# Local attention stage: norm roots, rotation products and the output bias computed in another way

## The edit

- Rotation: one product of 8 heads x 2 x 64 per piece against a joint table `spin` (cosine, and sine by the position it is read from), in place of two of 128x512. The swap of halves moves into the join's reads. The table of swapped scales is gone.
- Squares: one sum per pair of pieces, 1024 columns, in place of one per piece.
- Root: in place of a fold and eight small VectorE steps per half unit, ScalarE does Relu, Ln, Exp and Square on 128x16 (`root_guess`), and VectorE one Newton step of two instructions.
- Order: `root_guess(next, 0)` follows the copies of the probabilities, `root_guess(next, 1)` the first head copy; both root and last normalisation precede the layer-norm statistics on VectorE. ScalarE's Gelu table load stands after `copy_normed`, and the other table is the one with Ln and Exp.
- Output bias: b2 is row 86 of the last chunk of W2, against a row of ones in hT; the two GpSimd products for it and `midb` are gone.

```diff
     # ScalarE
         def square(n, p):
             act.wait_ge(qk_out, PIECES[n] + p + 1)
-            need(act, root_step, NF * HALVES[n] if n and p == 0 else 0)
+            need(act, squares_summed, HALVES[n] if p == 0 else 0)
...
+        def root_guess(n, half):
+            at = HALVES[n] + half + 1
+            act.wait_ge(squares_summed, at)
+            act.activation(excess[:, half], sums[:, half], ACT.Relu, bias=lb.tiny[:, 0:1]).then_inc(excess_done, 1)
+            act.wait_ge(excess_done, at)
+            act.activation(log[:, half], excess[:, half], ACT.Ln, scale=SUM_SCALE, bias=lb.tiny[:, 1:2]).then_inc(log_done, 1)
+            act.wait_ge(log_done, at)
+            act.activation(guess[:, half], log[:, half], ACT.Exp, scale=-0.5).then_inc(guess_made, 1)
+            act.wait_ge(guess_made, at)
+            need(act, product_done, at - 2)
+            act.activation(guess2[:, half], guess[:, half], ACT.Square, scale=GUESS_SCALE).then_inc(guess_squared, 1)
...
             if both_blocks(this):
                 copy_probs(this, 1)
+            if keys(next):
+                root_guess(next, 0)
             if whole(next):
                 square(next, 3)
             if whole(this):
                 copy_attn(this, 0)
                 copy_attn(this, 1)
-            if whole(this):
-                act.preload_act_table_set("gelu_and_others")
             if keys(next):
                 keep_keys(next)
                 copy_values(next, 0)
                 copy_head(next, 0)
+            if whole(next):
+                root_guess(next, 1)
+            if keys(next):
                 copy_head(next, 1)
                 copy_values(next, 1)
             if whole(this):
                 copy_normed(this)
+                act.preload_act_table_set("gelu_and_others")
                 gelu(this)
...
     # VectorE
-            dve.tensor_tensor(by_head(kept[:, p, :]), by_head(PIECE[p][:]), table, ALU.mult)
...
-            dve.tensor_tensor(halves(turned[:, p, :]), halves(PIECE[p][:])[:, :, ::-1, :], table, ALU.mult)\
+            wide = [P, 8, 2, HD]
+            piece = by_head(PIECE[p][:]).unsqueeze(2).broadcast_to(wide)
+            table = spin[:, n % 2, CHUNKS_OF(UNITS[n])[p] // 2].unsqueeze(1).broadcast_to(wide)
+            dve.tensor_tensor(spun[:, p, :].rearrange("p (h c d) -> p h c d", h=8, c=2), piece, table, ALU.mult)\
                 .then_inc(rotated, 1)
...
+        def sum_squares(n, half):
+            dve.wait_ge(squared, PIECES[n] + 2 * half + 2)
+            pair = squares[:, 2 * half:2 * half + 2, :].rearrange("p c (h d) -> p (c h) d", d=HD)
+            dve.tensor_reduce(sums[:, half], pair, AX, ALU.add).then_inc(squares_summed, 1)
+
+        def root(n, half):
+            at = HALVES[n] + half + 1
+            dve.wait_ge(guess_squared, at)
+            dve.scalar_tensor_tensor(product[:, half], sums[:, half], TINY, guess2[:, half], ALU.max, ALU.mult)\
+                .then_inc(product_done, 1)
+            need(dve, normed, NORMS[n])
+            dve.wait_ge(product_done, at)
+            dve.scalar_tensor_tensor(factor[:, half], product[:, half], -3.0, guess[:, half], ALU.add, ALU.mult)\
+                .then_inc(root_found, 1)
...
             if keys(next):
-                rotate_cos(next, 0)
-                rotate_sin(next, 0)
+                rotate(next, 0)
                 sum_squares(next, 0)
-                rotate_cos(next, 1)
-                rotate_sin(next, 1)
+                rotate(next, 1)
+                root(next, 0)
+            if whole(next):
+                rotate(next, 2)
+                rotate(next, 3)
                 sum_squares(next, 1)
...
             if whole(this):
                 new_mid(this)
             if whole(next):
-                sum_squares(next, 3)
+                root(next, 1)
+                normalise_last(next)
             if whole(this):
                 ln_stats(this)
-            if whole(next):
-                for k in range(0, 3):
-                    root(next, 1, k)
-            if whole(this):
                 ln_rows(this)
-            if whole(next):
-                for k in range(3, 8):
-                    root(next, 1, k)
-                normalise_last(next)
...
     # GpSimd
-            pool.tensor_tensor(heads[:, p, :], kept[:, p, :], turned[:, p, :], ALU.add).then_inc(joined, 1)
+            parts = spun[:, p, :].rearrange("p (h c two d) -> p h c two d", h=8, c=2, two=2)
+            whole_head = heads[:, p, :].rearrange("p (h two d) -> p h two d", h=8, two=2)
+            pool.tensor_tensor(whole_head, parts[:, :, 0], parts[:, :, 1, ::-1, :], ALU.add).then_inc(joined, 1)
```

More of the change, by code:

```diff
@@ L41 @@
 ROWS = [128, 128, FF - 256]
+ROWS_ONE = [128, 128, FF - 256 + 1]
 KEYS = 96
@@ L636, in front_scalar @@
         act.activation(f.hT[:, e, :], EXPERT[e % 4][:, 0:WINDOW], ACT.Gelu).then_inc(f.gelu_done2, 1)
-    act.preload_act_table_set("exp_and_others")
+    act.preload_act_table_set("natural_log_exp_and_others")
     act.wait_ge(lw.small_loaded, 16 * N_SMALL)
@@ L938, in front_gpsimd @@
         root(3, t)
-ROOT_GAIN = 256.0 / 3.0
+TINY = 1e-24
+SUM_SCALE = 2.0 ** 16
+GUESS_SCALE = 2.0 ** 8
+ROOT_GAIN = 2.0 ** -7
 def local_weights(mem):
@@ L950, in local_weights @@
     lw.qk_scale = mem.sbuf("qk_scale", [P, LAYERS, 2, HD])
-    lw.qk_swapped = mem.sbuf("qk_swapped", [P, LAYERS, 2, HD])
     lw.ln_scale = mem.sbuf("ln_scale", [P, LAYERS])
@@ L954, in local_weights @@
     lw.bias1 = mem.sbuf("bias1", [P, LAYERS, 2, FC])
-    lw.bias2 = mem.sbuf("bias2", [P, LAYERS, D])
     lw.cos_t = mem.sbuf("cos_t", [P, TILES, 2, HD])
@@ L964, in local_weights @@
     return lw
-N_SMALL = 16
+N_SMALL = 13
 def load_local_tables(sp, w, lw):
@@ L973, in load_local_tables @@
         (lw.qk_scale[:, :, 1, :], w["L1_ffn_k_scale"].partition_broadcast(P)),
-        (lw.qk_swapped[:, :, 0, :], w["q_swapped"].partition_broadcast(P)),
-        (lw.qk_swapped[:, :, 1, :], w["k_swapped"].partition_broadcast(P)),
         (lw.cos_t[:], w["cos"]), (lw.sin_t[:], w["sin"]), (lw.valid[:], w["valid"]),
@@ L978, in load_local_tables @@
         (lw.ln_scale[:], w["ln_g"]), (lw.ln_shift[:], w["ln_b"]), (lw.bias1[:], w["b1"]),
-        (lw.bias2[:], w["L1_ffn_b2"].partition_broadcast(P)),
     ]
@@ L997, in load_local_weights @@
                      .rearrange("l p n -> p l n")).then_inc(lw.w2_loaded, 16)
+    sp.dma_start(lw.w2[ROWS[2]:ROWS_ONE[2], :, 2, :], w["L1_ffn_b2"].partition_broadcast(1)).then_inc(lw.w2_loaded, 16)
     sp.dma_start(lw.wqkv[:, 1, :], w["L1_ffn_Wqkv"][1]).then_inc(lw.wqkv_loaded[1], 16)
@@ L1015, in local_buffers @@
     lb.aT = shelf.put("aT", [P, PAIRS, P])
[L1016 to L1019, removed]
+    lb.sums, lb.excess, lb.log, lb.guess, lb.guess2, lb.product = (
+        shelf.put(n, [P, 2, HEADS]) for n in ("sums", "excess", "log", "guess", "guess2", "product"))
+    lb.tiny = shelf.put("tiny", [P, 2])
+    lb.factor = shelf.put("factor", [P, 2, HEADS])
+    lb.spin = shelf.put("spin", [P, 2, 2, 2, HD])
     lb.row_top = shelf.put("row_top", [P, 2, 8])
@@ L1023, in local_buffers @@
     lb.mid = shelf.put("mid", [P, 2, D])
-    lb.midb = shelf.put("midb", [P, D])
     lb.st = shelf.put("st", [P, 6])
@@ L1031, in local_buffers @@
     lb.squares = shelf.put("squares", [P, 4, 512])
-    lb.kept = shelf.put("kept", [P, 4, 512])
-    lb.turned = shelf.put("turned", [P, 4, 512])
+    lb.spun = shelf.put("spun", [P, 4, 1024])
     lb.heads = shelf.put("heads", [P, 4, 512])
-    lb.magic = mem.sbuf("magic", [P, HEADS], I32)
     lb.band16 = mem.sbuf("band16", [P, TILES, 2, SEEN], BF16)
@@ L1049, in local_stage @@
     wqkv, wo, w1, w2 = lw.wqkv, lw.wo, lw.w1, lw.w2
-    ln_scale, ln_shift, bias1, bias2 = lw.ln_scale, lw.ln_shift, lw.bias1, lw.bias2
-    qk_scale, qk_swapped, cos_t, sin_t, band, valid = lw.qk_scale, lw.qk_swapped, lw.cos_t, lw.sin_t, lw.band, lw.valid
+    ln_scale, ln_shift, bias1 = lw.ln_scale, lw.ln_shift, lw.bias1
+    qk_scale, cos_t, sin_t, valid = lw.qk_scale, lw.cos_t, lw.sin_t, lw.valid
     band16 = lb.band16
@@ L1055, in local_stage @@
     low_rows, late_rows = slice(0, P // 2), slice(P // 2, P)
-    xs, squares, kept, turned, heads = lb.xs, lb.squares, lb.kept, lb.turned, lb.heads
-    cos_l, sin_l, factor, qT, kT = lb.cos_l, lb.sin_l, lb.factor, lb.qT, lb.kT
+    xs, squares, spun, heads = lb.xs, lb.squares, lb.spun, lb.heads
+    spin, factor, qT, kT = lb.spin, lb.factor, lb.qT, lb.kT
+    sums, excess, log, guess, guess2, product = lb.sums, lb.excess, lb.log, lb.guess, lb.guess2, lb.product
     v_raw, v_win, probs, row_top, rowsum, rowinv = lb.v_raw, lb.v_win, lb.probs, lb.row_top, lb.rowsum, lb.rowinv
-    pT, aT, mid, midb, st, mv, lnr = lb.pT, lb.aT, lb.mid, lb.midb, lb.st, lb.mv, lb.lnr
-    floor, magic, xn, xnT, gel, hT = lb.floor, lb.magic, lb.xn, lb.xnT, lb.gel, lb.hT
+    pT, aT, mid, st, mv, lnr = lb.pT, lb.aT, lb.mid, lb.st, lb.mv, lb.lnr
+    xn, xnT, gel, hT = lb.xn, lb.xnT, lb.gel, lb.hT
```

(74 more changed lines are left out.)

## What the kernel has to compute

```python
def l2norm(t):
    return t / jnp.maximum(jnp.linalg.norm(t, axis=-1, keepdims=True), 1e-12)

def attn_layer(x, Wqkv, qs, ksc, Wo):
    q, k, v = jnp.split(x @ Wqkv, 3, -1)            # each by heads
    q, k = l2norm(q) * qs, l2norm(k) * ksc
    q = q * cos * scale + rotate_half(q) * sin * scale
    k = k * cos / scale + rotate_half(k) * sin / scale
    return local_attention(q, k, v) @ Wo            # softmax over 64 keys a window

def ffn_layer(x, g, bln, W1, b1, W2, b2):
    xn = (x - mu) / jnp.sqrt(var + 1e-05) * g + bln
    a, gate = jnp.split(xn @ W1 + b1, 2, -1)
    return a * jax.nn.gelu(gate, approximate=False) @ W2 + b2

for i in range(6):
    x = attn_layer(shift_tokens(x), ...) + x
    x = ffn_layer(shift_tokens(x), ...) + x
```

## Where the time went without the edit

| | before |
|---|---|
| time, median of 3 (lowest to highest) | 439.96 us (438.79 to 443.25) |
| span of the profiled execution, slowest core | 438.0 us |
| spans of the 8 cores | 429.5 to 438.0 us |
| PE busy | 344.8 us, 79% |
| VectorE (DVE) busy | 302.2 us, 69% |
| ScalarE (ACT) busy | 229.4 us, 52% |
| GpSimd (POOL) busy | 200.6 us, 46% |
| chain that ended last | PE 28%, POOL 23%, issue 22%, DVE 21% |

### One profiled run, no edit

The page is one execution under the profiler, slowest core; times in us unless marked ns, Lnnn a source line. Parts: engine busy times, 40 slices in busy tenths (PEclk is TensorE's granted clock), DMA queues, the critical chain, the costliest instruction groups (busy, mean ns, idle before and its releaser), DMA issues.

```text
span 438.0 us, 9357 instructions; the slowest of 8 cores (429.5 to 438.0 us)
## 1 busy us (share of the span) xinstructions
PE 344.8 (79%) x3529; PEld 243.1 (55%) x3529; DVE 302.2 (69%) x790; ACT 229.4 (52%) x443; POOL 200.6 (46%) x226
## 2 busy tenths in 40 slices
PE   3786997885698998868888888878787878787674
PEld 3674593752466675524665656565555455555573
DVE  0266588649296967296979797967978697868502
ACT  2144713333356666535666675756476747565522
POOL 2535014726263655253746555463747364636300
PEclk9999888786588888867999999989999999998965
DMA  7889850000201041101010611043102510110100
GB/s 210 220 147 293 252 194 0 1 1 1 72 1 49 1 148 48 33 0 49 2 49 1 184 44 49 2 132 119 48 3 63 187 48 3 37 38 1 49 1 9
DMA packets 19479, 30.60 MB, mean 70 GB/s; under 512 B 6624, under 2 KB 13931, under 8 KB 18667
## 3 DMA queue, kind: packets, MB, share of 16 engines
q1 hardware_dynamic: 18515, 29.54, 24.1%
q10 hardware_dynamic: 920, 0.47, 0.4%
HBM read 22.04 MB, written 0.10 MB: 51 GB/s over the span
## 4 chain that ended last, share of the span: by engine, by line
PE 28%; POOL 23%; issue 22%; DVE 21%; DMA 2%; ACT 2%; POOLq 0%; ACTq 0%; DVEq 0%
POOL heads L1689 11%; POOL heads L1697 5%; PE bank L1215 5%; POOL probs L1703 5%; PE bank L1196 2%; PE bank L1285 2%; PE bank L429 2%; PE bank L1300 2%; DMA x_all<-in_x 2%; DVE xn_all L683 2%; PE bank L1292 2%; DVE turned L1504 2%; DVE row_top L1555 2%; DVE probs L1561 2%; POOL lnr L1720 2%
## 5 line engine op out<-in xcount | busy, mean ns | idle before, releaser
L1689 POOL TENSOR_TENSOR heads<-kept,turned 128x512 f32<-128x512 f32 x54 | 68.1, 1271 | 14.4 <-DVE turned L1504 14.4
L1697 POOL TENSOR_TENSOR heads<-heads,factor 128x512 f32<-128x512 f32 x41 | 48.8, 1204 | 53.1 <-DVE factor L1540 53.1
L1703 POOL TENSOR_TENSOR probs<-probs,rowinv 128x512 f32<-128x512 f32 x22 | 22.6, 1044 | 84.9 <-DVE rowinv L1568 84.9
L1175 PE MATMUL bank<-wqkv,xs 128*128 128x512 f32 x108 | 57.8, 662 | 1.8 <-ACT xs L1391 1.7
L1196 PE MATMUL bank<-ident,heads 128*128 128x128 f32 x216 | 36.3, 309 | 18.4 <-POOL heads L1697 18.2
L1196 PEld LDWEIGHTS bank<-ident,heads 128*128 128x128 f32 x216 | 28.2, 161 | 25.0 <-POOL heads L1697 25.0
L1498 DVE TENSOR_TENSOR kept<-bank,cos_l 128x512 f32<-128x512 f32 x54 | 37.0, 685 | 3.4 <-ACT squares L1396 3.4
L1555 DVE TENSOR_REDUCE row_top<-bank 128x8 f32<-128x512 f32 x22 | 15.2, 692 | 31.7 <-PE bank L1215 31.3
L1380 ACT COPY qT<-bank 64x512 f32<-64x512 f32 x52 | 30.2, 580 | 13.1 <-PE bank L1196 12.8
L1504 DVE TENSOR_TENSOR turned<-bank,sin_l 128x512 f32<-128x512 f32 x54 | 36.8, 681 | 0.0
L1512 DVE TENSOR_REDUCE factor<-squares 128x8 f32<-128x512 f32 x54 | 36.3, 675 | 0.0
(11 more groups left out here) (207 smaller groups left out, 765.0 us busy)
## 6 DMA issues: line engine op xcount, KB each, us to landing
wqkv<-in_L_ffn_Wqkv SPq DMA_DIRECT2D x6, 1536.0 KB, 9.1
v_win<-v_raw SPq DMA_DIRECT2D x21, 256.0 KB, 3.2
v_win<-v_raw SPq DMA_DIRECT2D x18, 128.0 KB, 3.2
w<-in_L_ffn_W SPq DMA_DIRECT2D x6, 341.0 KB, 8.4
w_ew<-in_L_ffn_ew SPq DMA_DIRECT2D x2, 512.0 KB, 5.2
w<-in_L_ffn_W SPq DMA_DIRECT2D x2, 384.0 KB
s_wk<-in_L_xattn_W_K SPq DMA_DIRECT2D x1, 512.0 KB, 4.9
s_wq<-in_L_xattn_W_Q SPq DMA_DIRECT2D x1, 512.0 KB, 8.8
```

What stands on the lines that cost most here:

```text
L1175: pe.matmul(PIECE[p][:], xs[:, 0:P], wqkv[:, layer % 2, first:first + 512], start=True, stop=True).then_inc(qk_out, 1)
L1689: pool.tensor_tensor(heads[:, p, :], kept[:, p, :], turned[:, p, :], ALU.add).then_inc(joined, 1)
L1697: pool.tensor_tensor(h, h, r, ALU.mult).then_inc(normed, 1)
L1703: pool.tensor_tensor(p, p, r, ALU.mult).then_inc(probs_done, 1)
```

## Measured

Slower: a run takes 1.5% more time than it did.

The changed kernel took 448.03 us (median of 4 runs, 443.01 to 453.72), the kernel before 439.38 us beside it. The ratio is 1.0152, with a 95% interval of 1.0086 to 1.0218: slower, since the interval lies above 1, though it doesn't settle whether by more than 2%. The forecast was 437 us with a range of 430 to 444. In some executions of either kernel the cores of one die ran at a lower clock and the time was longer, as in the one of 453.72 us; every ratio with an interval leaves those out, and so isn't the quotient of the two medians.

What follows compares the result with a forecast made beforehand. A chain through several engines, VectorE the fullest, was to set each step's end. Steps between two-block units 0, into a one-block unit -0.3 us, out of one -0.5 us, four of each: -3 us, giving 437 us, range 430 to 444.

Steps and rivals of the forecast that it cites:

- VectorE would have less work: Fold and eight small root steps leave VectorE, two small ones come, products and sums merge: some 4 us less per whole unit.
- VectorE is the fullest engine of the stage: In the local stage, a chain through several engines sets a step's end, with VectorE the fullest of them.
- little of the freed work reaches the end: Of some 4 us less VectorE work in a whole unit, little was to reach the step's end.
- `new_mid` could come at most 0.7 us earlier: new_mid, started at 332.12 us, follows the product with the attention output, ended at about 331.4: only 0.7 us to gain.
- The lateness of the statistics: Layer-norm statistics on VectorE follow the last normalisation, at about 334.5 us, where before they began at 333.72.
- The four small activations: ScalarE's second-half guess: four dependent activations behind the first head copy, 0.25 us each, done at about 333.5 us.
- GpSimd's power for the layer norm: Behind the statistics on GpSimd, it no longer waits for the joins, giving back most of their lateness.
- the Gelu table load would disappear in the wait for the gate product: ScalarE's table load, 1.28 us, moves behind the normed copy, into a wait of 1.02 us for the gate product.
- The terms by kind of step: Between two-block units 0, into a one-block unit -0.3 us, out of one -0.5 us; with four of each, -3 us.
- The step that failed most: The sum had terms by kind of step alone, -3 us in all; the forecast named no term for TensorE's clock.
- a slower case, 446 us: Guesses cost ScalarE more: 0.5 us late in each of 13 steps adds 6.5 us; slower by over 1% had chance 0.19.

## Review

### Why the prediction was wrong

The forecast was 437 us, and 448.03 was measured. The main cause of the loss: on VectorE the layer-norm statistics were put behind the second root, which waits for a guess that ScalarE gives late. That lengthened TensorE's idleness ahead of the transposed normed rows from 1.30 to 2.15 us in steps out of two-block units (units with two blocks of scores). It made each step longer, and behind such stretches TensorE's clock fell from 2.4 to 1.2 GHz more often: in 26 of 48 such steps on the eight cores, against 8 of 46 before. With the statistics put back ahead of the root, and nothing else altered, the kernel took 424.69 us, against 443.94 for the kernel before on that chip, and the clock fell in none of the 48. With the idle stretches of the changed kernel filled by products that nobody reads, it took 435.41 us, 0.983 of the kernel before, and the mean granted clock from 200 to 400 us was 1.00 on every core.

- That VectorE would have less work was right: the forecast said about 4 us a whole unit, and the busy time fell by 42.7 us, 3.3 for each of 13. That VectorE is the fullest engine of the stage was not: on core 2 before, from 200 to 400 us, it was busy for 159.7 us and TensorE for 161.7.
- That little of the freed work reaches the end held only for this order. With the statistics ahead of the root, the eight steps from the fourth `new_x` to the twelfth took 172.4 us, against 182.7 before.
- That `new_mid` could come at most 0.7 us earlier held; it came 0.38 us earlier. Counted from the `new_x` of the step before, it started at 13.76 us instead of 14.14.
- The lateness of the statistics, forecast as 0.8 us, was 0.92 (16.66 instead of 15.74 us into the step). The four small activations took 1.14 us where 1.0 had been taken.
- The forecast let GpSimd's power for the layer norm, no longer queued behind the joins, give back most of that lateness. This step failed: it gave back 0.45 of the 0.92 us. The normed rows came 0.47 us late (18.02 instead of 17.55 us into the step). The steps between two-block units became longer by as much, and those into a one-block unit by 0.21 us.
- That the Gelu table load would disappear in the wait for the gate product was right. With the load moved out of the way, the kernel took 449.08 us, 1.0169 of the kernel before, where the changed kernel was at 1.0152.
- The terms by kind of step were 0 between two-block units, -0.3 us into a one-block unit and -0.5 us out of one. At full clock they measured +0.47, +0.21 (22.57 against 22.36 us) and nothing. With three steps of each kind in the stage (the forecast took four), this makes some +2 us instead of -3.
- The step that failed most is the one that the sum doesn't hold: it took every step at full clock. One two-block step took 24.74 us instead of 23.21 with the clock low for a part of it. On core 2 the stretch from the first to the last `new_x` took 303.1 us, and 291.4 with the idle stretches filled, a difference of 11.7 us. That is more than the whole loss, since the kernel before also had such falls, only fewer.
- The forecast had named a slower case, 446 us, by 0.5 us of late statistics and table load in each of 13 steps. That its time lies near the measured one is luck: the statistics cost 0.47 or 0.21 us in six steps, the table load nothing, and the clock the rest.

The Trainium skill, "TensorE: Matmul & The Clock Gate", section "What's actually happening", says that TensorE's default state is throttled and that activity releases the throttle. The trace agrees in one step: the granted clock was 0.51 from 242 to 244 us, behind 2 us in which TensorE was busy for 0.42 us, and 1.00 again from 246 us, after 4 us in which it was busy throughout. Behind 2.14 us of idleness in the next step it did not fall.

Open: whether the clock falls in a given step isn't settled by the program alone. Two steps of the same kind in one execution, out of a one-block unit, took 24.53 us at a mean clock of 0.86 and 22.58 at 1.00. The second of three steps between two-block units had a lower clock on all eight cores and the third on none, behind stretches of the same length. What the bias row, the joint rotation product and the summing by pairs are worth each was not measured apart.

### What to carry to other kernels

When work moves to another engine, look at what stands behind the wait for its result in the order of the engine that is relieved: a short chain that TensorE waits for (here the statistics) goes ahead of it. Here that was worth some 17 us in eight steps. Put the moved work where its inputs are ready, not behind a copy that waits for something else. Count TensorE's idle stretches as well as busy time: one that grows from 1.3 to 2.15 us can cost more through the clock than through itself, and a step timed at full clock is then too low a price.

### What the runs showed of the hardware

Work that nobody needs can pay: 8 products of bf16 128x512, 1.89 us of TensorE, in each step out of a two-block unit into a whole one, and 7 in each out of a one-block unit, brought the time from 448.03 to 435.41 us (not on the same chip; the ratios to the kernel before are 1.0152 and 0.9826). On core 2 the second step between two-block units took 24.74 us in the changed kernel, at a mean clock of 0.93, and 23.21 us with the products in it, at 1.00.

Small VectorE instructions on SBUF waited for GpSimd. The Newton product on 128x16 elements took 0.17 us at 263.40 us, with GpSimd idle, and 1.12 us in the first half of the same step. VectorE's timeline after:

```profile
256.86 1.12 DVE L1529 SCALAR_TENSOR_TENSOR product<-sums,guess 128x16 f32<-128x16 f32 x1 [0.26 <-ACT guess L1407]
```

and GpSimd's:

```profile
256.68 1.27 POOL L1664 TENSOR_TENSOR heads<-spun 128x512 f32<-128x512 f32 x1 [0.98 <-DVE spun L1516]
```

The two end at 257.98 and 257.95 us. The fold of the kernel before did the same, from 257.91 to 258.67 us with a join from 257.37 to 258.65, so a good part of its mean of 732 ns was such waiting, and the product that replaced it inherited it, with a mean of 609 ns. The Trainium skill, "SBUF — State Buffer", section "SBUF: two separate sides", says that a VectorE instruction with two SBUF inputs and a GpSimd instruction that reads SBUF take a shared pair of ports by an exclusive lock: the one that starts first holds it for the whole instruction, and the other blocks. These rows agree with it.
